# A graph layer with linear attention and experts: table rows in a new layout, stored from ScalarE's queue

## The chip, the cores and the metric

The kernel runs on one core of a Trainium2 chip. The metric is the device time of one execution in microseconds, the median of several runs.

## The reference

For 6250 nodes of width 256 a layer is computed in float32: a layer norm, to its result two branches side by side, and then a mixture of experts.

```python
xn = _layernorm(x)
# branch 1: attention weights from two gathered rows per node, 4 heads of 64
xt = (xn @ weight).reshape(-1, 4, 64)
alpha_l = einsum('ehd,hd->eh', xt[row], attn_l)      # row = src
alpha_r = einsum('ehd,hd->eh', xt[col], attn_r)      # col = dst
alpha = softmax(leaky_relu(alpha_l + alpha_r, 0.01), axis=1)
gnn = einsum('nh,nhd->nd', alpha[:n], xt[col[:n]])   # repeated 4 times over the width
# branch 2: q, k, v = xn @ Wqkv.T + b, 8 heads of 32; a second-order expansion of
# attention: sums over all nodes of kn*kn*v, kn*v and v, then one output per node
x = x + gnn + mix @ Wproj.T + bproj
# experts: top 1 of 8, capacity 977 rows each, y = relu(h @ w1 + b1) @ w2 + b2
x = x + ffn(_layernorm(x))
```

Only the first 6250 edges count, one per node.

## The kernel before

The program has three stages, each written as one function that returns a part for each engine's queue. The queues run in order, and every dependence is a semaphore by hand.

**Stage A, `build_a`: the nodes, in 50 tiles of 125.** For each tile t the x rows are loaded two tiles at a time, six ahead (L352); VectorE takes the statistics (tile t+4), ScalarE normalises (`xn`, tile t+2) and TensorE transposes (L519). ScalarE and VectorE split the transposed rows in a high and a low part (`xT_hi`, L466, and `xT_lo`, L614) so that three passes of float32r make one float32 product. `project` (L497) then makes three products: K with four columns `W_L` behind it into `p_k`, Q and V into `p_qv`, and the table row (256 columns of `weight` and four columns `W_R`) into the right half of `p_t`, behind the transposes. ScalarE's steps in a tile are: the copy of K and the wrap (L425, L429) with the eviction of the four `alr` columns between them (L427), `xn`, copies of q and v, squares, `std`, the eviction to `t_st` (L455), `norm` (L458), `xT_hi`. VectorE and GpSimd make the products of K with itself (`feat`, L585, L598 and L400), TensorE adds them up over all tiles in `p_acc` and `p_sum` (L561, L565, L570).

`t_st` has two halves. The sync queue stores tile t-1's half as 125 rows of 260 floats to `table` in memory (L359); ScalarE waits for the store of tile t-2 before it writes the half again (`s_tst`). The same queue stores two tiles of `alr` (L362, pieces of 16 B), in odd steps a blank of 328 rows to `slots` (L364, 24 of them in all, out of an SBUF tile of 82 partitions with two rows each, read twice), and in even steps issues the next x load.

Before the loop the weights are split too: `w_hi` on ScalarE (L471 to L479), `w_lo` on VectorE (L647 to L659), with the columns `W_R` and `W_L` made on VectorE from `attn_r` and `attn_l` (L641, L643). `s_whi` and `s_prep` count these steps.

**Stage B, `build_b`: 25 pairs of tiles.** GpSimd gathers, two pairs ahead, the `table` row of each node's `dst` and the 16 B of `alr_table` at its `src` (L833, L836). It may start when all stores and blanks of stage A have landed. TensorE, ScalarE and VectorE evaluate the expansion for the pair, project it, add the parts, norm the row and compute the gate of the experts; GpSimd scatters the finished rows to their places in `slots` (L816). The last three pairs have a tail written out by hand: `turn_rows`, `gate_rows` and `places` on TensorE, `turned_x` and `logits` on ScalarE, `part(...)` on VectorE. Both of the last gate inputs are turned into the one buffer `x_T`.

**Experts, `build_experts`.** Each of 8 experts has two halves of 492 rows, loaded from `slots` (L1599). The sync queue loads the next expert's `w1` (L1594), two row halves and `w2` (L1604) in that order. TensorE runs 18 warm-up products (L1688) while the first rows load.

Of the kernel before, what the change touches and what calls it, by code (L numbers as in the profile page):

```python
# [16 lines left out]
F32 = mybir.dt.float32  # L17
# [11 lines left out]
GH, GD = 4, 64  # L29
# [104 lines left out]
def build(nc, x, src, dst, wg, attn_l, attn_r, wqkvT, bqkv, wprojT, bproj, temp, gate_w, gate_b, w1, b1, w2, b2,  # L134
          consts, pair_sel, out, table, alr_table, slots):
# [3 lines left out]
    alr_v = alr_table.rearrange("(t p) d -> p t d", p=PT)  # L139

    with ExitStack() as whole:
# [12 lines left out]
        with ExitStack() as nodes:  # L154
            def keep(name, shape, dt=F32):
# [12 lines left out]
            xx = keep("xx", [128, G, 2, ND])  # L168
# [12 lines left out]
            sync_a, gpsimd_a, scalar_a, tensor_a, vector_a, sel_raw, acc_sb, x5, p_acc, p_sum = build_a(  # L181
                nc, sem, ExitStack(), x_v, src, dst, wg, attn_l, attn_r, wqkvT, bqkv, temp, consts, table_v, alr_v, slots,
                x_all, q_full, idx_all, cst, ident, rq, ones64, temp_p, sel, marks)
            sync_b, gpsimd_b, scalar_b, tensor_b, vector_b, bring, turn_first = build_b(
                nc, sem, ExitStack(), table, alr_table, out_v, slots, x_all, q_full, idx_all, cst, ident, coef, coef5, lin,
# [36 lines left out]
def build_a(nc, sem, scope, x_v, src, dst, wg, attn_l, attn_r, wqkvT, bqkv, temp, consts, table_v, alr_v,  # L222
            slots, x_all, q_full, idx_all, cst, ident, rq, ones64, temp_p, sel, marks):

    with scope:
# [44 lines left out]
        alr = sb("alr", [PT, TILES, GH])  # L270
        acc_sb = sq_full
        x5 = ext_full[:].rearrange("p s h d -> p (s h d)")[:, 0:G * H * ND].rearrange("p (g h i) -> p g h i", g=G, h=H)
# [18 lines left out]
        s_alr, s_kc, s_qc, s_v, s_xt = sem("s_alr"), sem("s_kc"), sem("s_qc"), sem("s_v"), sem("s_xt")  # L291
# [11 lines left out]
        XT0 = 2 * PT  # L303
# [18 lines left out]
        def attn_cols(a):  # L322

            return view(a[:, 0, W_R:W_R + 1], 0, [[WC, 2], [W_L - W_R, 2], [1, GH]])
# [4 lines left out]
        def sync_a(sp, bring):  # L329
# [19 lines left out]
            def step(t, u, div):  # L349
# [131 lines left out]
        def tensor_a(pe, turn_first):  # L481
# [4 lines left out]
            def project(to, u, c0, n, done, bias=None):  # L486

                passes = [(xT, w, k) for k in range(2) for xT, w in ((xT_hi, w_hi), (xT_hi, w_lo), (xT_lo, w_hi))]
                for i, (xT, w, k) in enumerate(passes):
                    last = i == len(passes) - 1  # L490
                    if last and bias:
                        at, width, first = bias
                        if first:
                            pe.wait_ge(s_whi, 3)
                            pe.wait_ge(s_prep, 8)
# [1347 lines left out]
```

## Time and profile before

| | |
|---|---|
| median of 3 runs | 1188.73 us (1187.99 to 1188.86) |
| profiled execution | 1182.9 us |
| its span | 1181.1 us |
| stage A / B / experts in it, about | 0 to 341 / 341 to 774 / 774 to 1181 us |
| PE busy | 1089.5 us (92%) |
| DVE / ACT / POOL busy | 859.2 / 728.1 / 620.0 us |
| DMA queue of the sync and ScalarE's engines | 16.3% + 0.3% of 16 engines |

The page gives the busy time of each engine, the chain of work that ended last, the costliest groups of instructions by line, and the DMA issues. The trace behind it answers for any stretch. PE is TensorE, DVE VectorE, ACT ScalarE, POOL GpSimd, and SPq and ACTq the queues of the sync engine and of ScalarE when they issue DMAs. A matmul's busy time is pipelined, so a full PE is not a PE at its peak. Idle time matters only where its end is on the chain.

### The profile page before, as it was taken

How to read it: one execution, taken by the hardware profiler on the slowest of the kernel's cores; microseconds unless marked ns; L12 is line 12 of the kernel's file. 1: busy time of each engine (PE TensorE's matmuls, PEld its weight loads, DVE VectorE, ACT ScalarE, POOL GpSimd, SP SyncE). 2: the span in 40 equal slices, each digit the busy share in tenths (PEclk: the TensorE clock that was granted, in tenths of full speed). 3: DMA queues.
4: the chain of work that ended last, by engine and by line, in shares of the span. 5: the costliest groups of instructions: out<-in, count | busy, mean ns of one | idle time of the engine just before them, and what ended most of it. 6: DMA issues, size and time to landing. Idle time of an engine off the chain costs nothing.

```text
span 1181.1 us, 29623 instructions
## 1 busy us (share of the span) xinstructions
PE 1089.5 (92%) x9917; PEld 841.8 (71%) x9917; DVE 859.2 (73%) x2235; ACT 728.1 (62%) x1515; POOL 620.0 (52%) x612
## 2 busy tenths in 40 slices
PE   4999899889999999999999999659999999999992
PEld 3666666566665767676666766459999998999992
DVE  6988888888875677777777777634777767777753
ACT  4555555555557777766776767336666666767662
POOL 4877677767776566666666665410124223322323
PEclk9999999999999999999999999869999999999996
DMA  4222222222311111212111114141233222332200
GB/s 115 68 65 66 64 68 65 66 64 71 89 44 36 34 46 50 54 47 53 50 44 48 47 46 134 54 113 41 70 72 106 86 72 79 102 84 71 73 15 17
DMA packets 72445, 76.45 MB, mean 65 GB/s; under 512 B 30023, under 2 KB 59336, under 8 KB 72255
## 3 DMA queue, kind: packets, MB, share of 16 engines
q1 hardware_dynamic: 45050, 55.90, 16.3%
q0 software_dynamic: 26896, 19.11, 6.9%
q10 hardware_dynamic: 432, 0.57, 0.3%
q8 instruction: 39, 0.64, 0.2%
q14 instruction: 28, 0.23, 0.1%
HBM read 42.29 MB, written 35.80 MB: 66 GB/s over the span
## 4 chain that ended last, share of the span: by engine, by line
PE 60%; DMA 29%; ACT 3%; DVE 3%; issue 3%; POOL 1%; SPq 0%; DVEq 0%; ACTq 0%; POOLq 0%
DMA table<-t_st 24%; PE p_o L1727 12%; PE p_h L1704 12%; PE p_y L1020 8%; PE p_sel L1004 7%; PE p_dp L1121 4%; DMA q_all<-in_w 3%; PE p_tr L1080 2%; PE p_y L1039 2%; PE p_dp L1053 2%; PE p_tr L1133 1%; PE p_x L1712 1%; PE p_dp L1063 1%; PE p_tr L1106 1%; DMA x_all<-in_x 1%
## 5 line engine op out<-in xcount | busy, mean ns | idle before, releaser
L1621 POOL DMA_INDIRECT out<-res,token x64 | 98.2, 1535 | 305.1 <-DVE res L1803 290.5
L854 ACT ACTIVATE sq<-p_sel 128x1000 f32<-128x1000 f32 x200 | 202.0, 1012 | 68.4 <-PE p_sel L1004 68.1
L400 POOL TENSOR_TENSOR feat<-qk_ext 125x544 f32<-125x544 f32 x150 | 179.2, 1224 | 48.4 <-ACT qk_ext L429 48.2
L1748 DVE TENSOR_TENSOR h_lo<-h,h_hi 128x492 fp32r<-128x492 f32 x128 | 85.0, 668 | 100.0 <-ACT h_hi L1648 99.5
L1727 PE MATMUL p_o<-w_hi,h_hi 128*123 128x256 f32 x512 | 146.1, 285 | 0.9 <-DVE h_lo L1748 0.9
L1727 PE MATMUL p_o<-w_hi,h_lo 128*123 128x256 f32 x512 | 143.8, 281 | 0.0
L1727 PE MATMUL p_o<-w_lo,h_hi 128*123 128x256 f32 x512 | 143.7, 281 | 0.0
L1644 ACT ACTIVATE h<-p_h,b_now 128x492 f32<-128x492 f32 x128 | 85.1, 665 | 76.9 <-PE p_h L1704 70.1
L585 DVE TENSOR_TENSOR feat<-p_k,qk_ext 125x2176 f32<-125x2176 f32 x50 | 121.2, 2425 | 13.3 <-ACT qk_ext L429 12.6
L561 PE MATMUL p_acc<-feat,v 125*32 125x512 f32 x800 | 106.1, 604 | 2.3 <-POOL kv L407 2.3
L1020 PE MATMUL p_y<-sq,coef 128*32 128x250 f32 x1600 | 105.3, 380 | 2.8 <-ACT sq L854 2.4
L1704 PE MATMUL p_h<-xTe_hi,w_hi 128*128 128x492 f32 x256 | 99.6, 389 | 1.6 <-DVE xTe_lo L1762 1.4
L1704 PE MATMUL p_h<-xTe_lo,w_hi 128*128 128x492 f32 x256 | 99.4, 388 | 0.0
L1004 PE MATMUL p_sel<-q_hlT,sel 64*128 64x250 f32 x800 | 99.2, 326 | 0.0
L1704 PE MATMUL p_h<-xTe_hi,w_lo 128*128 128x492 f32 x256 | 99.2, 388 | 0.0
L1727 PEld LDWEIGHTS p_o<-w_hi,h_hi 128*123 128x123 f32 x512 | 94.1, 184 | 6.6 <-issue 2.4
L1727 PEld LDWEIGHTS p_o<-w_lo,h_hi 128*123 128x123 f32 x512 | 94.2, 184 | 3.6
L1004 PEld LDWEIGHTS p_sel<-q_hlT,sel 64*128 64x128 f32 x800 | 59.5, 185 | 50.6 <-issue 45.5
L1727 PEld LDWEIGHTS p_o<-w_hi,h_lo 128*123 128x123 f32 x512 | 94.0, 184 | 0.0
L816 POOL DMA_INDIRECT slots<-row,slot x50 | 62.2, 1245 | 54.3 <-issue 52.5
L833 POOL DMA_INDIRECT rows<-table,idx x50 | 65.2, 1304 | 32.2 <-POOL idx L829 22.4
L1648 ACT ACTIVATE h_hi<-h 128x492 fp32r<-128x492 f32 x128 | 78.8, 616 | 4.1
(257 smaller groups left out, 2795.6 us busy)
## 6 DMA issues: line engine op xcount, KB each, us to landing
q_all<-in_w SPq DMA_DIRECT2D x16, 1024.0 KB, 12.9
slots<-blank SPq DMA_DIRECT2D x24, 334.4 KB
slot_rows<-slots SPq DMA_DIRECT2D x16, 501.6 KB
table<-t_st SPq DMA_DIRECT2D x50, 127.0 KB
out<-row SPq DMA_DIRECT2D x25, 250.0 KB
x_all<-in_x SPq DMA_DIRECT2D x22, 250.0 KB
out<-res,token POOLq DMA_INDIRECT x64, 5.2
q_all<-in_b SPq DMA_DIRECT2D x1, 984.0 KB
```

The costliest lines, as they stand in the source:

```text
L400: pool.tensor_tensor(products(u, h, h + 1), held_k(u, h, h + 1), shifted_k(u, h, h + 1), ALU.mult).then_inc(s_kkp, 1)
L561: pe.matmul(p_acc[g][q, :], v2[:, n, R * g + r, :], feat[:, n, R * g + r, 0:NF], start=first, stop=last, skip_group_check=True)
L585: dve.tensor_tensor(products(u, 0, R), raw_k(u, 0, R), shifted_k(u, 0, R), ALU.mult).then_inc(s_kk, 1)
L854: act.activation(sq[:, g, r:r + 2, 2 * h:2 * h + 2, :].rearrange("p r c n -> p r (c n)"), bank[:].rearrange("p (r n) -> p r n", r=2)[:, :, ...
L1004: mm = pe.matmul(bank[:, 512 * hp + c * NP:512 * hp + (c + 1) * NP], sel[rows_, hp * CH + 2 * h + c, :], q_hlT[rows_, p, b, :], start=True ...
L1020: mm = pe.matmul(p_y[g][q, 0:NP], coef[:, g, c, q], sq[:, g, r, c, :], start=g == 0 and c == 0, stop=g == 1 and c == CH - 1, skip_group_ch ...
L1621: pool.indirect_dma_start(out, bass.IndirectOffsetOnAxis(ap=token[:, (2 * p + b - 2) % 4, i:i + 1], axis=0), res[:, b, i, :], None, bounds ...
L1644: act.activation(h32[:, c % 4, :], p_h[c % 2][:, 0:HALF], ACT.Relu, bias=b1_now[:, p, c:c + 1]).then_inc(s_h32, 1)
L1648: act.activation(h_hi[:, c % 4, :], h32[:, c % 4, :], ACT.Copy).then_inc(s_hhi, 1)
L1704: mm = pe.matmul(p_h[c % 2][:, 0:HALF], w[:, p, kk, c * 128:(c + 1) * 128], x[:, b, kk, :], start=n == 0, stop=n == 5)
L1727: mm = pe.matmul(p_o[by][i // 2][0:SP_, (i % 2) * D:(i % 2 + 1) * D], a[:, cy % 4, i * SP_:(i + 1) * SP_], w[:, py, cy, :], start=cy == 0 ...
L1748: dve.tensor_tensor(h_lo[:, c % 4, :], h32[:, c % 4, :], h_hi[:, c % 4, :].bitcast(F32), ALU.subtract).then_inc(s_hlo, 1)
```

## The change

- A `table` row has 264 floats: four `W_L` columns, 256, four `W_R` columns. The K product is 256 wide. `alr`, its eviction, its store and `alr_table` are gone, and so are the waits on `s_alr`. Stage B gathers the 16 B of `src` out of `table` itself, as entry 66 x src of a view in pieces of four floats.
- The store of tile t is issued by ScalarE, behind `norm` of tile t.
- The blank tile keeps 82 partitions and has four rows on each; its store waits for the eviction of tile t-1.
- Before the loop, the order of the weight pieces and of the first tiles' statistics is another, and 9 spare products take the place of 7.
- `xx` lies in spare room of another tile.
- The tail of stage B counts the places of pair 22 first and turns the last pair into a buffer of its own (`q_fT`).
- The sync queue waits for both row halves of expert 0 before it loads `w1` of expert 1; 12 warm-up products in place of 18.

```diff
-TW = D + GH
+TW = D + 2 * GH
-W_XT, W_R, W_K, W_L = 2 * D, 3 * D, 3 * D + GH, 4 * D + GH
+W_L, W_XT, W_R, W_K = 2 * D, 2 * D + GH, 3 * D + GH, 3 * D + 2 * GH
...
-        BI_A, AGAIN = 2, 2
+        BI_A = 4
-        blank = sb("blank", [BLANK // (AGAIN * BI_A), BI_A, RW])
+        blank = sb("blank", [BLANK // BI_A, BI_A, RW])
...
-                if inside(t - 1, TILES):
+                if u == 1 and inside(t - 1, 2 * FILLS_A):
                     sp.wait_ge(s_xt, t)
-                    sp.dma_start(table_v[:, t - 1, :], t_st[:, 1 - u, :]).then_inc(s_tst[1 - u], 16)
-                if u == 0 and inside(t - 2, TILES):
-                    sp.wait_ge(s_alr, t)
-                    sp.dma_start(alr_v[:, bass.ds(t - 2, 2), :], alr[:, bass.ds(t - 2, 2), :]).then_inc(s_zero, 16)
-                if u == 1 and inside(t - 1, 2 * FILLS_A):
                     sp.dma_start(slots[bass.ds(t * (BLANK // 2) - BLANK // 2, BLANK), :]
-                                 .rearrange("(p r i) d -> p r i d", r=AGAIN, i=BI_A),
-                                 blank[:].unsqueeze(1).to_broadcast([BLANK // (AGAIN * BI_A), AGAIN, BI_A, RW])
-                                 ).then_inc(s_zero, 16)
+                                 .rearrange("(p i) d -> p i d", i=BI_A), blank[:]).then_inc(s_zero, 16)
...
-                    act.activation(alr[:, t, :], p_k[u][0:PT, D:D + GH], ACT.Copy).then_inc(s_alr, 1)
...
                     act.activation(norm[:, u, :], ssm[:, u, :], ACT.Sqrt).then_inc(s_norm, 1)
+                    act.wait_ge(s_xt, t + 1)
+                    act.dma_start(table_v[:, t, :], t_st[:, u, :]).then_inc(s_tst[u], 16)
...
-            act.activation(w_hi[:, :, W_K:W_K + D], w_raw[:, :, W_K:W_K + D], ACT.Copy).then_inc(s_whi, 1)
-            step(-1, 1, lambda d, n: (d - 1) // n)
+            step(-1, 1, lambda d, n: (d - 1) // n, ("xn",))
+            act.wait_ge(s_wk, 16)
+            act.activation(w_hi[:, :, W_K:W_K + D], w_raw[:, :, W_K:W_K + D], ACT.Copy).then_inc(s_whi, 1)
+            act.wait_ge(s_bias, 48)
+            act.activation(b_two[:], b_raw, ACT.Copy).then_inc(s_whi, 1)
+            step(-1, 1, lambda d, n: (d - 1) // n, ("rest",))
...
-                            alr_g[:, p, u, :], None, alr_table,
+                            alr_g[:, p, u, :], None, entries,
...
             routed(PAIR_N - 3)
-            turned_x(PAIR_N - 2, p_tr)
+            logits(GEV_P22, 1, 2, p_sel[0])
+            turned_x(PAIR_N - 2, p_tr, x_T)
+            turned_x(PAIR_N - 1, p_sel[1], q_fT[:, 1, :, :])
...
             pe.wait_ge(s_gev, PAIR_N - 2)
+            pe.wait_ge(s_sqd, PAIR_N * FILLS)
+            places(PAIR_N - 3, p_sel[0])
             turn_rows(PAIR_N - 2, p_tr)
...
-        WARM_UP = 18
+        WARM_UP = 12
...
+                    if isinstance(e, int) and e == 0:
+                        sp.wait_ge(s_rows[0], 16)
+                        sp.wait_ge(s_rows[1], 16)
```

## Rows read from the trace of the kernel before

**Rows 1.** The page: the chain that ended last, by line.
```profile
DMA table<-t_st 24%; PE p_o L1727 12%; PE p_h L1704 12%; PE p_y L1020 8%; PE p_sel L1004 7%; PE p_dp L1121 4%; DMA q_all<-in_w 3%; PE p_tr L1080 2%; PE p_y L1039 2%; PE p_dp L1053 2%; PE p_tr L1133 1%; PE p_x L1712 1%; PE p_dp L1063 1%; PE p_tr L1106 1%; DMA x_all<-in_x 1%
```
**Rows 2.** That chain in order of time: start, length in us, what.
```profile
41.26 12.38 DMA table<-t_st
...
289.20 12.58 DMA table<-t_st
```
**Rows 3.** ScalarE's timeline, tiles 2 and 3: start, length, instruction, [idle before <-releaser].
```profile
34.95 0.39 ACT L455 ACTIVATE t_st<-p_t 125x260 f32<-125x260 f32 x1
36.59 0.22 ACT L458 ACTIVATE norm<-ssm 125x16 f32<-125x16 f32 x1 [1.25 <-DVE ssm L593]
36.90 0.38 ACT L466 ACTIVATE xT_hi<-p_t 128x250 fp32r<-128x250 f32 x1
37.75 0.39 ACT L425 ACTIVATE qk_ext<-p_k 125x256 f32<-125x256 f32 x1 [0.47 <-PE p_k L497]
38.03 0.17 ACT L427 ACTIVATE alr<-p_k 125x4 f32<-125x4 f32 x1
...
40.70 0.38 ACT L455 ACTIVATE t_st<-p_t 125x260 f32<-125x260 f32 x1
```
**Rows 4.** The same timeline later, and at the last tile.
```profile
210.78 0.39 ACT L455 ACTIVATE t_st<-p_t 125x260 f32<-125x260 f32 x1 [2.57 <-DMA table<-t_st]
...
337.33 0.39 ACT L455 ACTIVATE t_st<-p_t 125x260 f32<-125x260 f32 x1 [1.83 <-DMA table<-t_st]
```
**Rows 5.** Twelve tiles: us, busy (count) PE, PEld, DVE, ACT, POOL; clock, DMA, GB/s.
```profile
132.10:210.60 78.50, 70.61 (x840) 48.72 (x840) 66.75 (x156) 42.79 (x144) 57.88 (x60) 1.00 0.22 66
```
**Rows 6.** The sync queue's timeline in the loop: start and length of each issue.
```profile
197.93 3.82 SPq L359 DMA_DIRECT2D table<-t_st  x1
...
203.75 3.33 SPq L359 DMA_DIRECT2D table<-t_st  x1
...
209.44 0.85 SPq L352 DMA_DIRECT2D x_all<-in_x  x1
```
**Rows 7.** DMA from 204.5 to 206 us: packets, and the share of 16 engines.
```profile
DMA packets 34, 0.07 MB, mean 47 GB/s; under 512 B 0, under 2 KB 0, under 8 KB 34
...
q1 hardware_dynamic: 34, 0.07, 13.0%
```
**Rows 8.** The same view from 783 to 789 us, where `slots` rows are loaded.
```profile
DMA packets 116, 0.47 MB, mean 79 GB/s; under 512 B 3, under 2 KB 3, under 8 KB 116
...
q1 hardware_dynamic: 116, 0.47, 19.1%
```
**Rows 9.** DMA issues: two groups (ns min/median/max), and one in ScalarE's timeline.
```profile
L359 SPq DMA_DIRECT2D table<-t_st x40: 274/3160/4166, 59.7 to 313.7; - x40
L364 SPq DMA_DIRECT2D slots<-blank x24: 709/903/1936, 25.2 to 324.8; - x24
1.16 0.47 ACTq L416 DMA_DIRECT2D qk_ext<-in_attn_r  x1
```
**Rows 10.** The start: VectorE's and GpSimd's timelines, and the chain.
```profile
19.04 1.23 DVE L656 TENSOR_TENSOR w_lo<-w_raw,w_hi 128x1024 fp32r<-128x1024 f32 x1
19.70 0.62 POOL L393 TENSOR_TENSOR temp_p<-temp_p 128x2 f32<-128x2 f32 x1 [14.48 <-DMA temp_p<-in_temp]
20.94 3.57 POOL L400 TENSOR_TENSOR feat<-qk_ext 125x544 f32<-125x544 f32 x3
28.54 1.00 PE p_acc L561 x8
```
**Rows 11.** The page's row of the scatters (mean ns), and the chain behind them.
```profile
L816 POOL DMA_INDIRECT slots<-row,slot x50 | 62.2, 1245 | 54.3 <-issue 52.5
774.29 10.71 DMA slot_rows<-slots
```
**Rows 12.** Expert 1's weights: the sync queue's issue, and ScalarE's first piece.
```profile
774.99 0.84 SPq L1594 DMA_DIRECT2D q_all<-in_w  x1
814.34 0.61 ACT L1666 ACTIVATE w_hi<-q_all 128x512 fp32r<-128x512 f32 x1
```

More of the change, by code:

```diff
@@ L134, in build @@
 def build(nc, x, src, dst, wg, attn_l, attn_r, wqkvT, bqkv, wprojT, bproj, temp, gate_w, gate_b, w1, b1, w2, b2,
-          consts, pair_sel, out, table, alr_table, slots):
+          consts, pair_sel, out, table, slots):
     x_v = x.rearrange("(t p) d -> p t d", p=PT)
@@ L302, in build_a @@
         BRING = 44
[L303 removed]
+        XT0 = 512 - TW
         KK = 3
@@ L418, in scalar_a, with step @@
             act.activation(norm[:, 0, 0:1], eps_t[:], ACT.Sqrt).then_inc(s_init, 1)
-            def step(t, u, div):
+            def step(t, u, div, parts=("xn", "rest")):
                 if inside(t, TILES):
@@ L430, in step @@
                                    ACT.Copy).then_inc(s_wrap, 1)
-                if inside(t + 2, TILES):
+                if "xn" in parts and inside(t + 2, TILES):
                     act.wait_ge(s_nmr, t + 3)
@@ L446, in step @@
                     act.activation(qk_sq[:, u, 0:D], q_all[:, t, :], ACT.Square).then_inc(s_sq, 1)
-                if inside(t + 3, TILES):
+                if "rest" in parts and inside(t + 3, TILES):
                     act.wait_ge(s_mv, t + 4)
@@ L461, in step @@
                     act.activation(sel[:].rearrange("p s m -> p (s m)"), sel_raw, ACT.Copy).then_inc(b_sel, 1)
-                if inside(t + 2, TILES):
+                if "rest" in parts and inside(t + 2, TILES):
                     act.wait_ge(s_tp, t + 3)
@@ L603, in step @@
                     dve.reciprocal(rq[:, t, :], norm[:, u, 0:H]).then_inc(s_qn, 1)
-                if inside(t + 3, TILES):
+                if "main" in parts and inside(t + 3, TILES):
                     dve.wait_ge(s_std, t + 4)
@@ L610, in step @@
                                       ALU.mult, ALU.mult).then_inc(s_nmr, 1)
-                if inside(t + 2, TILES):
+                if "main" in parts and inside(t + 2, TILES):
                     dve.wait_ge(s_hi, t + 3)
@@ L678, in ps @@
             return scope.enter_context(nc.psum_tensor(name, [128, 512 * banks], F32))
+        entries = table.rearrange("n (e g) -> (n e) g", g=GH)
         PAIR_N = TILES // 2
@@ L749, in build_b @@
         FILLS = len(ORDER)
-        GEV_G23, GEV_P22, GEV_G24, GEV_P23, GEV_P24 = range(PAIR_N - 1, PAIR_N + 4)
+        GEV_P22, GEV_G23, GEV_G24, GEV_P23, GEV_P24 = range(PAIR_N - 1, PAIR_N + 4)
         LOADS = 4 * 16
@@ L1495, in vector_b @@
             part(PAIR_N, "rows")
-            part(PAIR_N + 1, "rows")
             part(PAIR_N, "share")
             part(PAIR_N + 1, "place", GEV_P22)
+            part(PAIR_N + 1, "rows")
             part(PAIR_N + 1, "route", GEV_G23)
+            part(PAIR_N + 2, "route", GEV_G24)
             part(PAIR_N + 1, "share")
-            part(PAIR_N + 2, "route", GEV_G24)
             part(PAIR_N + 2, "place", GEV_P23)
@@ L1837 @@
     table = nc.dram_tensor("table", (N, TW), F32, kind="Internal").ap()
-    alr_table = nc.dram_tensor("alr_table", (N, GH), F32, kind="Internal").ap()
     slots = nc.dram_tensor("slots", (E * SLOTS, RW), F32, kind="Internal").ap()
-    build(nc, *args, out, table, alr_table, slots)
+    build(nc, *args, out, table, slots)
     r = launch(nc, [{"in_" + k: v for k, v in arrays.items()}], core_ids=[0])
```

106 lines of the change are left out of this document (50 added, 56 removed).

## The prediction

> **What bounds the kernel now.** I read the page's chain of work first, then the chain in order of time, then ScalarE's and the sync queue's timelines over the node stage, then the DMA view of single microseconds. The page puts 24% of the span on one transfer, the store of a tile's row into `table` [rows 1]. In order of time it is the same piece over and over: 21 pieces of 12 to 13 us, one per two tiles, from 41 us to 314 us [rows 2]. The reader should see what it holds up. `t_st` has two halves, so ScalarE may write tile t only when the store of tile t-2 has landed. In the first tiles nothing waits and tiles follow each other in 40.70 - 34.95 = 5.75 us [rows 3]. Later every second eviction sits idle for up to 2.57 us behind that store [rows 4]. From the eviction of tile 3 (40.70) to that of tile 49 (337.33) there are 46 tiles in 296.6 us, 6.45 us each [rows 3, 4]. What comes next behind this wait is TensorE: over 12 tiles it is busy 70.61 us, 5.88 a tile, VectorE 66.75, 5.56 a tile [rows 5]. So the floor of a tile is 5.75 to 5.88 us and the loop stands 0.6 to 0.7 us above it.
>
> Why does a store of 127 KB take 12.4 us? In a stretch where only blank rows move, the 16 engines are busy 13.0% of the time, that is 2.08 engines, with 34 packets of 2088 B in 1.5 us [rows 7]. So a blank store runs on two DMA engines, at 47 GB/s for both; its 342 KB take 7.3 us by this rate. The mean over the loop is 0.22 of 16, 3.5 engines [rows 5]: two that never rest and some that are half busy. The sync queue puts a table store, the small `alr` store, a table store, a blank and an `x_all` load into one queue per pair of tiles [rows 6], and on those two engines each waits for all before it. A pair takes about 13.1 us because the two engines need 13.1 us for its packets: 7.3 to 8 for the blank, the remaining 5.1 to 5.8 for the loads, the two table stores and `alr`. The wait on `t_st` is the symptom, the two engines are the bound.
>
> The Trainium skill, DMA: Bandwidth & Descriptors, section on why a DMA increments its semaphore by 16, says that a transfer is spread over the largest number of engines up to 16 that divides its slowest dimension: 2 for the 82 partitions of `blank`, 5 for 125. By that rule the trace agrees for the blank with 2.08 engines [rows 7].
>
> **The change, part by part.** First, the blank. It keeps its 82 partitions, so I expect it to stay on two engines, but its pieces grow from 2088 to 4176 B. The nearest row for pieces of 4176 B is the expert stage's row load: 113 such packets (116 less 3 small) in 6 us on 19.1% of 16, 3.06 engines, 79 GB/s, 26 per engine [rows 8], against 23.5 per engine now [rows 7]. 171 KB per engine then take 6.6 us, not 7.3. Bounds: nothing gained (7.3), or the full 0.7; it is a load from memory and the blank a store to it, so I take 0.7 and keep 0 for the range. Second, the `alr` store and its eviction go. 250 pieces of 16 B, 50 per engine if five share them, cost 0.5 us of those two engines: no row isolates this, so between 0 and 0.9, and I take 0.5. The pair then needs 13.1 - 0.7 - 0.5 = 11.9 us of the two engines, 5.95 a tile. The loads of `x_all` are asked six tiles ahead, so a lag of some 8 us over the loop is absorbed: 0.2 us a tile. That makes 5.75 to 5.95, at TensorE's floor.
>
> Third, the table stores move to ScalarE's queue. They no longer stand behind a blank and an x load. A store issued after `norm` (36.8) has until two tiles later minus the gap before, some 9 us, to land, against 12.4 now. On the two engines its 25 pieces per engine would take turns with the blank's 4176 B pieces, 25 x (0.05 + 0.16) = 5.3 us plus 2 us of latency. The wait on `t_st` falls away, and the next limit is TensorE, whose own wait for that eviction falls with it.
>
> Fourth, what it puts on ScalarE. Each tile gets one DMA issue between `norm` and `xT_hi`, and behind it are queued `xT_hi` of tile t+2 and the copy of K of tile t+1, for which VectorE's and GpSimd's products wait. From the end of `norm` (36.81) to the start of that copy (37.75) are 0.94 us, with `xT_hi` 0.38 in it [rows 3]; about 0.47 is free. Without `alr` (0.17 long, 0.14 in the pipeline) the loop K copy, product, sums, `norm` closes 0.14 sooner [rows 3]. So 0.61 us of issue is hidden; beyond it each 0.1 us costs 0.1 us a tile, 4.6 us in all. At 0.61 + 0.70 = 1.31 us it would eat the whole gain. What an issue costs ScalarE here no row shows under load. Bounds: 0.47 us in ScalarE's own issue at the start [rows 9], with nothing queued, and 3.16 us, the sync queue's median for this very store, up to 4.17, when its queue is full; its blank issues in the same congestion take 0.90 [rows 9]. ScalarE's queue would hold at most two short stores, so I take 0.7, between 0.47 and 0.90. That gives 5.75 + 0.09 = 5.84 us a tile, beside the 5.75 to 5.95 of the two engines.
> Loop: 46 x (6.45 - 5.84) = 28 us saved.
>
> Fifth, the sync queue. It keeps x loads and blanks. The blank now waits for the eviction of the tile before; queued behind it is only the next `x_all` load, which is wanted four tiles later. Free.
>
> Sixth, the start. VectorE's last piece for Q and V ends at 20.27 [rows 10] and TensorE starts on them at 20.41. The new order brings the attention columns ahead of the third tile's statistics and the biases ahead of the split of Q and V, so this may come 2 to 3 us sooner. But `temp_p` lands at 19.70 and GpSimd's first products start at 20.94 as before [rows 10], busy for 3.57 us, and two shorter steps follow before the first tile can be summed: 26 us or so, against 28.54 now [rows 10]. The gain is at most 2.8; I take 2.3, bounds 0 and 2.8.
>
> Seventh, between the stages. GpSimd may gather only when all stores and blanks have landed. Blanks are now spread over the shorter loop and may end late: cost 0 to 5 us, I take 1. `xx` only changes its place and the gather of 16 B entries has the same pieces from `table`: nothing.
>
> Eighth, the end of the attention stage. The second gate input no longer waits for `x_T` to be free, and the places of pair 22 are counted first, so its scatters leave GpSimd before the last two pairs come. The last six scatters leave GpSimd one behind the other, 1.25 us each and an issue gap [rows 11]; two of them are then out of the way: worth 0 to 2, I take 1.1.
>
> Ninth, expert 0. Its row load takes 10.71 us from issue [rows 11], on three engines, 41 pieces each, 6.5 us by the rate of rows 8. During it 1 MB of expert 1's `w1` moves too, issued at 774.99 [rows 12]. The new wait holds `w1` until both row loads are in. Then the first should land in about 8.4 us: 2.3 saved, bounds 0 and 3.5. Behind that wait on the sync queue stand `w1`, two row loads and `w2` of expert 1. They would start at 787 or so, and the first piece of `w1` is wanted at 814.34 [rows 12]: covered by 27 us, more than twice what the row load takes. Six fewer warm-up products lie in that wait: nothing.
>
> Sum: -28 - 2.3 + 1 - 1.1 - 2.3 = -32.7 us. The profiled execution took 1182.9 us (span 1181.1), 5.8 below the median of the three runs, 1188.73. So 1150 in its terms and 1156.0 in those of the median.
>
> **The rivals.** A: ScalarE is blocked by its issues, and the kernel is slower. Place: the issue after `norm`, behind a DMA front end that still works on the sync queue's x load and blank. Price: 3.16 us instead of 0.7. If one of the two stores of a pair meets it, a tile takes 5.75 + (3.16 - 0.61)/2 = 7.03 us, 0.58 above today, 46 x 0.58 = +27 and with the 5 us from elsewhere +22: 1211. It decides from a mean of 1.31 us on. For it: the sync queue's table issues do last that long although the instruction alone takes 0.27. Against it: those come third and fourth in a full queue, while x and blank issues stay at 0.85 to 0.90 in the same congestion [rows 6, 9]; and with no gain left there is less backlog to be blocked by.
> B: the two engines stay the bound and 4176 B pieces bring nothing. The pair needs 12.6 us, 6.3 a tile, less the absorbed 0.2: 6.1 to 6.3. The loop gives 7 to 16, with the rest 12 to 21: about 1172. The wait would then sit on `x_all` loads, not on `t_st`. For it: 22% busy hides two engines at their limit; against: rows 8. The Trainium skill, same page, section Issuing engines are not separate DMA queues, says that transfers of different issuers share the same 16 engines and that spreading them saves only issue time. By that rule the move alone gives nothing, and B is what it would leave; the trace so far agrees only in that two engines are full.
> C: the new pair is free of the wait but the issue is 0.9 to 1.2 us: 6.04 to 6.34 a tile, 1165 to 1179.
>
> **How the numbers follow.** Forecast 0.50, 1149 to 1162, with 1156.0. B 0.15, C 0.13, both up to 1186. A 0.17, from 1191 up to 1215. The remaining 0.05 is a draw in which an issue of 1.3 us eats the gain. Faster than by 0.2% (2.4 us, about what a measurement can tell from no change) is 0.78, same 0.05, slower 0.17. The range for 8 in 10 runs from 1148 to 1188, leaving out most of A and some of the best cases (all bounds at their good end: 32 + 2.8 + 2 + 3.5 = 40, 1148).
>
> **What would show it.** Right: evictions of `t_st` 5.8 us apart with no idle time behind the DMA; the table store gone from the chain, PE lines in its place; ScalarE's issue under 0.9 us; blank packets of 4176 B on 13% of the engines; the first row load at 8 to 9 us. Wrong: ScalarE's DMA issues of 2 us and more and K copies that come late (A), idle statistics behind `x_all` (B), a GpSimd wait of several us for the blanks before the first gather.

## The result, and the profile after

The changed kernel takes 1148.39 us (median of 4 runs, 1147.08 to 1153.96) against 1188.36 us before (4 runs, 1186.75 to 1188.86): ratio 0.9685, 95% interval 0.965 to 0.9721. Its profiled execution took 1153.96 us (span 1152.2), 5.6 above its median, while that of before lay 5.8 below the median. So the traces show 28.9 us of a gain that the medians put at 40. Two more executions of the changed kernel stand on record beside the four, at 1155.80 and 1150.65 us.

The page of after, busy time and the chain that ended last, by line (compare rows 1):

```profile
PE 1086.4 (94%) x9909; PEld 840.0 (73%) x9909; DVE 852.4 (74%) x2236; ACT 727.8 (63%) x1465; POOL 621.6 (54%) x612
...
PE 82%; DVE 6%; DMA 6%; ACT 2%; issue 2%; POOL 1%; ACTq 0%; DVEq 0%; SPq 0%; POOLq 0%
PE p_o L1726 13%; PE p_h L1703 13%; PE p_y L1016 8%; PE p_acc L554 8%; PE p_sel L1000 7%; PE p_qv L491 6%; PE p_dp L1117 4%; PE p_t L491 3%; PE p_k L491 3%; DMA q_all<-in_w 3%; PE p_tr L1076 2%; PE p_y L1035 2%; PE p_dp L1049 2%; PE p_tr L1129 1%; PE p_t L513 1%
```

The table store has left this list, and the projections of the node stage (p_qv, p_t, p_k) and p_acc stand in it. ScalarE's timeline of after, tiles 2 and 3 and the last one (compare rows 3 and 4):

```profile
34.19 0.39 ACT L446 ACTIVATE t_st<-p_t 125x264 f32<-125x264 f32 x1 [1.12 <-DMA table<-t_st]
35.09 0.22 ACT L449 ACTIVATE norm<-ssm 125x16 f32<-125x16 f32 x1 [0.51 <-DVE ssm L585]
35.09 0.27 ACTq L451 DMA_DIRECT2D table<-t_st  x1
35.49 0.38 ACT L459 ACTIVATE xT_hi<-p_t 128x250 fp32r<-128x250 f32 x1 [0.18 <-issue]
...
38.97 0.39 ACT L446 ACTIVATE t_st<-p_t 125x264 f32<-125x264 f32 x1
...
302.68 0.39 ACT L446 ACTIVATE t_st<-p_t 125x264 f32<-125x264 f32 x1
```

The DMA issue behind `norm` takes 0.27 us. From the eviction of tile 3 (38.97) to that of tile 49 (302.68) the 46 tiles take 263.7 us, 5.73 each, against 296.6 and 6.45 before: 32.9 us. TensorE is the bound over the same stretch as rows 5; columns as there:

```profile
132.10:210.60 78.50, 78.42 (x956) 55.69 (x948) 72.42 (x182) 48.98 (x151) 65.67 (x70) 1.00 0.22 74
```

The view of one tile, `t_st`, gives the loop in one line: first and last start of its 50 evictions, and what they waited for. Before, and then after:

```profile
L455 ACT ACTIVATE t_st<-p_t x50: 379/387/390, 24.4 to 337.3; 125x260 f32<-125x260 f32 x50
L359 SPq DMA_DIRECT2D table<-t_st x50: 268/2734/4166, 24.9 to 337.7; - x50
its engine sat idle before it (us, times) until:
  DMA table<-t_st: 45.3, 23
```

```profile
L446 ACT ACTIVATE t_st<-p_t x50: 385/390/396, 22.5 to 302.7; 125x264 f32<-125x264 f32 x50
L451 ACTq DMA_DIRECT2D table<-t_st x50: 268/269/561, 23.4 to 304.1; - x50
its engine sat idle before it (us, times) until:
  DMA table<-t_st: 6.3, 11
```

I call last minus first the loop: 312.9 us before, 280.2 after. It is the measure below. The three groups of experiments ran on three chips, on which the kernel before took 1188.4, 1182.2 and 1181.6 us, and the changed kernel itself ran only with the first group. So medians are compared within a group, and loops, read from the traces, across them.

The rest of the trace, after less before: the eviction of tile 3 comes 1.73 us sooner (38.97, 40.70), and the loop adds 32.92. From the last eviction to that of `s_two` 1.8 are given back (337.33 to 346.89, and 302.68 to 314.01). From there to the last scatter's issue (346.89 to 769.90, and 314.01 to 742.19) it is 5.2 us longer. The wait from the issue of expert 0's rows to its first `p_h` falls by 1.4 (15.45 to 14.06), and the experts are the same. Together 29.1, against 28.9 between the spans.

### The profile page after: what moved, and what is told of

It is laid out like the page before. It is cut to its first block, busy times and chain, and to the rows that moved or that the text cites. A ratio compares the mean times of both kernels' runs of the same rounds, so it can differ in the third digit from the quotient of the medians.

```text
span 1152.2 us, 29366 instructions
## 1 busy us (share of the span) xinstructions
PE 1086.4 (94%) x9909; PEld 840.0 (73%) x9909; DVE 852.4 (74%) x2236; ACT 727.8 (63%) x1465; POOL 621.6 (54%) x612
## 4 chain that ended last, share of the span: by engine, by line
PE 82%; DVE 6%; DMA 6%; ACT 2%; issue 2%; POOL 1%; ACTq 0%; DVEq 0%; SPq 0%; POOLq 0%
PE p_o L1726 13%; PE p_h L1703 13%; PE p_y L1016 8%; PE p_acc L554 8%; PE p_sel L1000 7%; PE p_qv L491 6%; PE p_dp L1117 4%; PE p_t L491 3%; PE p_k L491 3%; DMA q_all<-in_w 3%; PE p_tr L1076 2%; PE p_y L1035 2%; PE p_dp L1049 2%; PE p_tr L1129 1%; PE p_t L513 1%
```

## The experiments

**Group one: the parts of the change.** Theory 1 is the prediction's: the two DMA engines that carry the blank are the bound. Theory 2 is its rival: what matters is the place of the table store behind other transfers in the sync queue.

The change, with the table stores back on the sync queue:
```diff
-                    act.wait_ge(s_xt, t + 1)
-                    act.dma_start(table_v[:, t, :], t_st[:, u, :]).then_inc(s_tst[u], 16)
...
+                if inside(t - 1, TILES):
+                    sp.wait_ge(s_xt, t)
+                    sp.dma_start(table_v[:, t - 1, :], t_st[:, 1 - u, :]).then_inc(s_tst[1 - u], 16)
```


> The changed kernel with the table stores back on the sync queue, everything else as changed. Theory 1 (two DMA engines are the bound, the queue matters little): the pair of tiles needs about 11.9 us of them, a tile takes 5.95 us in place of 5.73, and the kernel about 1158 us. Theory 2 (what held the loop was that a store stands behind a blank and an x load in one queue): stores still land after 11 us or more, ScalarE waits for them in every second tile, 6.2 to 6.4 us a tile, 1170 to 1180 us.

Measured 1149.05 us (1148.3 to 1152.99), ratio 0.969 [0.9659, 0.9721], loop 279.8. Its rows in the view of `t_st`:
```profile
L448 ACT ACTIVATE t_st<-p_t x50: 381/388/394, 22.7 to 302.5; 125x264 f32<-125x264 f32 x50
L358 SPq DMA_DIRECT2D table<-t_st x50: 262/263/1100, 23.1 to 302.9; - x50
```
No eviction waits for a store, and the sync queue's issue of it falls from a median of 2.73 us to 0.26 although it stays where it was. In the finished kernel the part named in the change's title is worth nothing. Both theories missed this size: theory 1 had 1158 us, theory 2 1170 to 1180.

The change with the old blank, 164 pieces of 2088 B:
```diff
-        BI_A = 4
+        BI_A, AGAIN = 2, 2
```


> The changed kernel with the blanks in pieces of 2088 B again (82 partitions, two rows each, read twice). Theory 1: the two engines need some 0.7 us more per pair of tiles, 12.0 to 12.6 us, and a tile takes 5.9 to 6.2 us: 5 to 20 us more than the changed kernel. Theory 2: the stores go past the blanks in their own queue, nothing waits for a blank, no change (within 3 us of 1148).

1150.86 us (1149.33 to 1151.54), ratio 0.9695 [0.9668, 0.9721], loop 279.8. Also nothing that shows in the loop. That is what theory 2 expected; theory 1 had 5 to 20 us more. Why it can be so although the two engines carry more is worked out behind the table of loops.

The kernel before, with only its table stores on ScalarE's queue (the blank's store then waits for the eviction itself, as in the change):
```diff
-                    sp.dma_start(table_v[:, t - 1, :], t_st[:, 1 - u, :]).then_inc(s_tst[1 - u], 16)
...
+                    act.dma_start(table_v[:, t, :], t_st[:, u, :]).then_inc(s_tst[u], 16)
```


> The kernel before with one thing changed: table stores issued by ScalarE behind norm (and the blank waits for the eviction, as in the change). Theory 1: the two engines still need about 13 us per pair of tiles; less some 8 us that the x loads' lead absorbs, the kernel takes 1175 to 1186 us and the wait turns up at the x loads. Theory 2: the wait on the stores goes, 5.75 to 5.9 us a tile, 1156 to 1163 us.

1180.04 us (1176.51 to 1183.65, 10 runs), ratio 0.9937 [0.9918, 0.9956], loop 305.3. The wait for the store goes (0.4 us in all) and another comes. All engines' waits between 30 and 331 us, two of its lines:
```profile
engine line waited for: us in total, times, longest us
ACT norm L456 <- DVE ssm L593: 93.8, 48, 2.6
...
DVE stats L626 <- DMA x_all<-in_x: 20.4, 16, 2.3
```
The statistics now wait for `x_all`, as rival B had it. The old queue's work is still there; only what starves has changed. Theory 1 had 1175 to 1186 us here, theory 2 1156 to 1163.

The kernel before, with the blank from 8 partitions, one row on each, read 41 times, so that it runs on more engines (the DMA share rises from 0.22 to 0.40). Its pieces are also half as long, 328 of 1044 B:
```diff
-        blank = sb("blank", [BLANK // (AGAIN * BI_A), BI_A, RW])
+        BP = 8
...
+        blank = sb("blank", [BP, 1, RW])
```


> The kernel before with the blank out of 8 partitions, 41 rows each, in pieces of 1044 B. If the slowest dimension sets how many DMA engines work (82 gives 2, 8 gives 8), each of eight engines gets 41 pieces, some 2 us in place of 7.3 on two. Theory 1: the two busiest engines then need 8 us a pair, the loop falls to TensorE's 5.75 us a tile, all else as before: about 1156 us. Theory 2 (the order in the queue): the stores stand behind a blank that is gone in 2 us, the same 1156. If neither holds and small pieces are the cost (328 pieces for 164): no gain or a loss, 1188 or more.

1153.94 us (1151.49 to 1154.65), ratio 0.9716 [0.9689, 0.9744], loop 280.7, no wait of `t_st` for DMA. One edit that moves no store and removes none gives nearly the whole gain. Take load off the two engines and the loop falls to TensorE's floor. This run doesn't choose between the theories, for both had put it at 1156: a blank that is gone sooner also frees the queue behind it. It does show that pieces of 1044 B, twice as many, are no loss when more engines share them.

**Group two: the small store.** If neither the move nor the larger pieces is needed, the third part, the `alr` store's removal, must be enough. It is put back alone, 250 pieces of 16 B per pair of tiles, without the eviction and the TensorE columns that belonged to it. First with the table stores on the sync queue:
```diff
+                if u == 0 and inside(t - 2, TILES):
+                    sp.wait_ge(s_xt, t)
+                    sp.dma_start(alr_table.rearrange("(t p) d -> p t d", p=PT)[:, bass.ds(t - 2, 2), :],
+                                 x_all[:, bass.ds(t - 2, 2), 0:GH]).then_inc(s_old, 16)
```


> The changed kernel with the table stores on the sync engine's queue (as in the run that gave 1149.05) and, once per pair of tiles, a store of 250 pieces of 16 B on the same queue at the old place of the alr store (the data are 4 columns of x_all, already loaded; no eviction, no TensorE columns and no wait of ScalarE is added). Theory 3, the alr store alone is what made the old loop slow: about 24 us come back, 1170 to 1180, with sync-queue issues of 3 us and a wait of t_st for its store of 1 to 3 us in every second tile. Theory 1, the two engines that carry the blank are the bound and alr is 0.5 us (at most 0.9) of them per pair: the run without it stands at 11.5 us a pair, so at most 0.9 x 23 = 21 us and by the value taken 0.5 x 23 = 11 us: about 1160. Theory 4, the old loop's loss came from the eviction of alr by ScalarE and the TensorE columns behind it, not from the store: no change, 1148 to 1152.

1169.79 us (1167.29 to 1171.04), ratio 0.9887 [0.9864, 0.991], loop 296.8. A transfer of 4 KB per pair lengthens the loop by 17.0 us (279.8 without it), more than the 11 that theory 1's value gave and less than its limit of 21; theory 4, that the store costs nothing, is out:
```profile
L454 ACT ACTIVATE t_st<-p_t x50: 384/390/394, 22.3 to 319.1; 125x264 f32<-125x264 f32 x50
L359 SPq DMA_DIRECT2D table<-t_st x50: 262/1898/3467, 22.7 to 319.5; - x50
its engine sat idle before it (us, times) until:
  DMA table<-t_st: 29.5, 20
```
The long issues of the table store are back too. So they are a sign of a full queue, and no property of the store.

The same bytes in 125 pieces of 32 B:
```diff
-                                 x_all[:, bass.ds(t - 2, 2), 0:GH]).then_inc(s_old, 16)
+                                 x_all[:, bass.ds(t - 2, 1), 0:2 * GH]).then_inc(s_old, 16)
```


> As the kernel with the tiny store, but its 4000 B go in 125 pieces of 32 B instead of 250 of 16 B (8 columns of one tile of x_all per pair). If the count of pieces sets the cost, about half of what the 250 pieces cost: 1160 to 1165. If the bytes or the mere presence of one more transfer set it, the same as with 250 pieces. If only pieces under some size between 16 and 32 B are dear, close to 1149.

1156.4 us (1155.97 to 1157.39), ratio 0.978 [0.9761, 0.9798], loop 284.4. Equal bytes and half the pieces: 12.4 us less of loop than with 250. The count of pieces sets the cost, not the bytes.

250 pieces again, with the table stores on ScalarE's queue (the changed kernel plus the small store):

```diff
+                if u == 0 and inside(t - 2, TILES):
+                    sp.wait_ge(s_xt, t)
+                    sp.dma_start(alr_table.rearrange("(t p) d -> p t d", p=PT)[:, bass.ds(t - 2, 2), :],
+                                 x_all[:, bass.ds(t - 2, 2), 0:GH]).then_inc(s_old, 16)
```


> The changed kernel as it is, table stores on ScalarE's queue, plus the same tiny store of 250 pieces of 16 B per pair on the sync queue. Theory 3: the table stores no longer stand behind the tiny store in a queue, but the engines are the same; 1155 to 1180, with the idle time on statistics behind x_all, as in the kernel before with only its stores moved (1180). If it stays at 1149 to 1153, the move to ScalarE's queue is a cure for the tiny store and the two parts of the change overlap: either alone would do. Theory 1: 1160.

1156.84 us (1155.73 to 1158.51), ratio 0.9788 [0.9769, 0.9806], loop 287.2: 9.6 us less than with the stores on the sync queue. Here the move does help. `t_st` still waits 11.2 us for its store, and between 30 and 300 us the statistics wait 7.1 for `x_all`.

The changed kernel with the blank on 8 engines:

```diff
+        BP = 8
...
-        blank = sb("blank", [BLANK // BI_A, BI_A, RW])
+        blank = sb("blank", [BP, 1, RW])
```


> The changed kernel with the blank fill from 8 partitions (41 rows of 1044 B each, spread on 8 engines) in place of 82 pieces of 4176 B from 82 partitions on 2 engines. TensorE is busy all the time in the loop already, so by every theory nothing is left to gain there: 1147 to 1151. If the small pieces load the shared queues as they did in the kernel before with the same blank (1153.9 with alr), it may be 1 to 3 us slower.

1156.37 us (1154.67 to 1158.61), ratio 0.9783 [0.976, 0.9807], loop 286.2: 6.0 us longer than the changed kernel's, where 1 to 3 had been the most expected.
```profile
L447 ACT ACTIVATE t_st<-p_t x50: 385/388/392, 22.5 to 308.7; 125x264 f32<-125x264 f32 x50
L452 ACTq DMA_DIRECT2D table<-t_st x50: 267/269/552, 23.4 to 310.1; - x50
its engine sat idle before it (us, times) until:
  DMA table<-t_st: 14.5, 11
```
The table store is late again. Two things could make it so: from ScalarE it leaves 1.25 us after its eviction begins (median; 0.55 from the sync queue in the kernel before with this blank), and it now shares all of its engines with pieces of 1044 B. That the kernel before, with the same blank and the stores on the sync queue, had no such wait fits both; the cause stays open.

**Group three: the old queue rebuilt, and two prices.** The changed kernel with all of the old DMA work on the sync queue: table stores, blank of 2088 B pieces, small store. Only the small store's data differ (columns of `x_all`, no eviction).
```diff
+        BI_A, AGAIN = 2, 2
...
+                    sp.dma_start(table_v[:, t - 1, :], t_st[:, 1 - u, :]).then_inc(s_tst[1 - u], 16)
...
+                                 x_all[:, bass.ds(t - 2, 2), 0:GH]).then_inc(s_old, 16)
```


> The changed kernel with all three old loads of the sync queue back: table stores on the sync queue, the blank in 164 pieces of 2088 B, and the tiny store of 250 pieces of 16 B (data from x_all, so no eviction by ScalarE, no extra TensorE columns and no wait for them). The loop from the first to the last eviction of t_st took 312.9 us before, 296.8 with the tiny store and pieces of 4176 B. Theory 1 corrected (two engines are the bound; a pair of tiles costs them 0.66 us more with the small blank pieces and at least 1.35 us more with the tiny store): the whole old loop comes back, 311 to 314 us, ratio to the kernel before about 1.00, no less than 0.997. Rival: the 16 us between 312.9 and 296.8 came from alr's eviction on ScalarE and the columns and waits that it put on TensorE; then the loop stays at 297 to 300 and the ratio at 0.989.

1179.66 us (1178.26 to 1182.37, 10 runs), ratio 0.9991 [0.9976, 1.0005], loop 308.5. The DMA work alone brings back 28.3 of the 32.7 us between the two loops. The last 4.4 are left, by subtraction and across two chips, for the eviction of `alr`, its columns and its waits, which this kernel doesn't have; no run has them alone, and on this chip the medians of the two kernels can't be told apart. I had expected a loop of 311 to 314.
```profile
L456 ACT ACTIVATE t_st<-p_t x50: 383/389/392, 22.4 to 330.9; 125x264 f32<-125x264 f32 x50
L359 SPq DMA_DIRECT2D table<-t_st x50: 269/2868/4033, 22.9 to 331.3; - x50
```

The same without the small store:

```diff
-                    sp.dma_start(alr_table.rearrange("(t p) d -> p t d", p=PT)[:, bass.ds(t - 2, 2), :],
-                                 x_all[:, bass.ds(t - 2, 2), 0:GH]).then_inc(s_old, 16)
```


> The same without the tiny store: table stores on the sync queue and the blank in pieces of 2088 B; start, attention stage, tail and expert 0 as in the changed kernel. Theory 1 corrected: 12.77 us per pair less at least 1.35 is 11.4, at TensorE's floor: loop 280 to 283 us, ratio 0.967 to 0.971, so removing the tiny store alone is enough. If the move to ScalarE's queue hides a backlog of the small pieces (as it hid 8 to 10 us where the tiny store was there), the loop comes out 5 to 10 us longer, 285 to 290, ratio 0.974 to 0.978.

1160.15 us (1157.55 to 1161.82), ratio 0.982 [0.9789, 0.9851], loop 288.0, with 20.6 us of waits for the table store. With the stores on ScalarE's queue the same transfers gave 279.8, so here the move hides 8.2 us. Theory 1 had 280 to 283 without it, so removing the small store alone is not enough.

What ScalarE can carry: two further DMA issues of 16 B each behind every table store.
```diff
+                    for n in range(2):
+                        act.dma_start(spare_rows[n:n + 1, bass.ds(t, 1), :], cst[0:1, 0:4].unsqueeze(1)
+                                      ).then_inc(s_two_more, 16)
```


> The changed kernel with two further DMA issues of 16 B each on ScalarE behind every table store, so three in place of one per tile, to price what ScalarE can take before a tile gets longer. The prediction said that 0.61 us of issue per tile is hidden and each 0.1 us beyond it costs 0.1 us per tile. An issue now takes 0.27 us: three are 0.81, and 0.2 us x 46 tiles = 9 us, loop 289 us, ratio about 0.977. If ScalarE has more room than that, the loop stays at 280 to 282, ratio 0.969; if the tiny pieces themselves cost the queue (2 per tile against 250 per pair in the runs with the tiny store), that is under 1 us.

1225.13 us (1221.29 to 1228.23), ratio 1.0381 [1.0349, 1.0413], loop 353.5, which is 1.50 us more per tile where I had expected 0.2. The view of `spare_rows`, ScalarE's timeline in two tiles, and the sync queue's ahead of the first of them:
```profile
L455 ACTq DMA_DIRECT2D spare_rows<-cst x100: 233/324/2015, 23.8 to 378.3; - x100
```
```profile
153.27 0.22 ACT L451 ACTIVATE norm<-ssm 125x16 f32<-125x16 f32 x1 [1.66 <-DVE ssm L590]
153.41 0.27 ACTq L453 DMA_DIRECT2D table<-t_st  x1
153.84 3.07 ACTq L455 DMA_DIRECT2D spare_rows<-cst  x2
157.03 0.38 ACT L464 ACTIVATE xT_hi<-p_t 128x250 fp32r<-128x250 f32 x1 [3.54 <-PE p_t L496]
...
161.89 0.27 ACTq L453 DMA_DIRECT2D table<-t_st  x1
162.33 0.62 ACTq L455 DMA_DIRECT2D spare_rows<-cst  x2
163.07 0.38 ACT L464 ACTIVATE xT_hi<-p_t 128x250 fp32r<-128x250 f32 x1 [1.10 <-issue]
```
```profile
151.81 0.25 SPq L359 DMA_DIRECT2D slots<-blank  x1
152.70 0.29 SPq L352 DMA_DIRECT2D x_all<-in_x  x1
```
The first issue takes 0.27 us (median), the two behind it 0.62 in one tile and 3.07 in another. The long ones are not spread at random: from 60 to 290 us they come in every second tile, and each time the sync queue has issued a blank some 2.1 us and an `x_all` load 1.2 us before. In the tiles between, with nothing from the sync queue for 9 us, three issues in a row take their 0.23 to 0.27 each. The sync queue's own issues stay at 0.25 to 0.29. So it takes both: several issues in a row on ScalarE, and the sync queue's transfers just before. That is the place that rival A named, and it makes the kernel 3.8% slower than before; the change, with one issue per tile, stays clear of it. No run has the three issues without the blank, so the part of the blank in it is read from this order alone.

The changed kernel without the sync engine's wait for expert 0's rows, and with 18 warm-up products:
```diff
-                        sp.wait_ge(s_rows[0], 16)
-                        sp.wait_ge(s_rows[1], 16)
```


> The changed kernel without the sync engine's wait for the first two row loads of expert 0 ahead of expert 1's weights, and with 18 warm-up products as before. Prediction: the row load of expert 0 takes 10.7 us instead of 8.4 when expert 1's w1 moves beside it, so 2.3 us longer (bounds 0 to 3.5). By the trace of the changed kernel the load took 9.3 us against 10.7: 1.4 us, ratio 0.9695 to 0.971. A rival: that 1.4 us is a draw of the two executions, and the load takes 9.3 without the wait too: no change.

1154.42 us (1153.5 to 1155.14), ratio 0.9771 [0.9745, 0.9798]. The ratio can't be set beside 0.9685 from another chip, for the effect sought is a fifth of the difference. The chains can: up to the issue of the rows the two traces run alike (746.60 and 746.59). The load without the wait, and then with it:
```profile
746.60 10.41 DMA slot_rows<-slots
```
```profile
746.59 9.32 DMA slot_rows<-slots
```
With the wait it was 9.08 in the kernel with stores on the sync queue, and 8.96 to 9.51 in all ten traces of the new layout that have it. So the wait is worth 0.9 to 1.5 us.

## Why the prediction was right, and where its steps were not

The loops, in us:

| loop | table stores on the sync queue | on ScalarE's queue |
|---|---|---|
| small store, blank of 2088 B | 308.5 (312.9 with `alr` evicted) | 305.3 (`alr` evicted) |
| small store, blank of 4176 B | 296.8 | 287.2 |
| small store of half the pieces, 4176 B | 284.4 | not run |
| no small store, blank of 2088 B | 288.0 | 279.8 |
| no small store, blank of 4176 B | 279.8 | 280.2 |

These loops are taken from the first eviction to the last, and the first tiles run at TensorE's pace in every kernel, before a backlog has built up. The pace behind them is read from the starts of the evictions of tiles 24 and 44, ten pairs apart, in us a pair:

| pace | table stores on the sync queue | on ScalarE's queue |
|---|---|---|
| small store, blank of 2088 B | 12.94 (13.04 with `alr` evicted) | 12.91 (`alr` evicted) |
| small store, blank of 4176 B | 12.40 | 12.32 (tiles 32 to 44) |
| small store of half the pieces, 4176 B | 11.77 | not run |
| no small store, blank of 2088 B | 11.94 | 11.46 |
| no small store, blank of 4176 B | 11.46 | 11.52 |

**The bound: right.** 279.8 to 280.7 is a floor that four kernels share; 280.2 / 24.5 pairs is 11.44 us a pair, and TensorE is busy 78.42 of 78.50 us in it. Above the floor, with the stores on the sync queue, the pace follows the load of the two engines: 12.94 with everything, 12.40 with larger pieces in the blank, 11.94 without the small store. Both together would give 11.40, and the kernel with both runs at the floor, 11.46. That the two terms add up is therefore not contradicted, but the floor hides whether they do.

Moving the stores leaves the pace alone and puts off its onset. In the kernel before with only its stores moved, tiles 4, 16, 24 and 44:
```profile
47.44 0.39 ACT L453 ACTIVATE t_st<-p_t 125x260 f32<-125x260 f32 x1
...
117.04 0.39 ACT L453 ACTIVATE t_st<-p_t 125x260 f32<-125x260 f32 x1 [0.27 <-DMA table<-t_st]
...
169.07 0.38 ACT L453 ACTIVATE t_st<-p_t 125x260 f32<-125x260 f32 x1
...
298.20 0.38 ACT L453 ACTIVATE t_st<-p_t 125x260 f32<-125x260 f32 x1
```
That is 11.60 us a pair up to tile 16, near the floor, and 12.91 from tile 24 on, against 13.04 with the stores in their old place. By an estimate from these paces it runs ahead of the two engines for some 8 pairs, by 1.4 us each, before something has to wait: 11 to 12 us. The changed kernel with the old blank runs ahead by only 11.94 - 11.46 = 0.48 a pair, 11.5 us in 24 pairs, so its loop ends about where the waiting would begin. By this estimate the larger pieces looked free only because the loop is short; no run has a longer one. The move looked free because the two other parts reach the floor without it. The small store did not look free: put back into the finished kernel it costs 7.0 us (287.2 against 280.2).

The Trainium skill, DMA: Bandwidth & Descriptors, Queues, rings and completion order, says that SP and ACT each own a row of rings on the same 16 engines, and that an engine takes turns between the rows at the granularity of packets. The traces agree in the direction: with the engines overloaded (small store, 4176 B) a table store on the other row comes sooner, 287.2 against 296.8, and `x_all` late in its place.

**The blank: mechanism right, size too large.** Predicted 0.7 us per pair (bounds 0 and 0.7). Measured 12.94 - 12.40 = 0.54 in pace; over the whole loop (308.5 - 296.8) / 24.5 = 0.48.

**The small store: much too small, and its bound too.** Predicted 0.5 us per pair (0 and 0.9), taken off a need of 13.1, which is a pace. Measured 12.94 - 11.94 = 1.00 in pace; over the whole loop (308.5 - 288.0) / 24.5 = 0.83. With half the pieces the pace falls by 12.40 - 11.77 = 0.63. It was the larger of the two parts, and I treated it as the smaller. Together the two take 1.54 us a pair off where 1.2 was predicted. The floor takes no note of the surplus, so this error cost the forecast nothing.

**The move of the stores: the step that failed.** The prediction let the wait on `t_st` fall away because the stores leave the sync queue. They do not have to: 279.8 with them there, 280.2 without, 1149.05 and 1148.39 us. The first two steps had already taken the load under TensorE's floor. Where they have not, the move gains 9.6 us (296.8 to 287.2), 8.2 (288.0 to 279.8) and, with `alr` evicted, 7.6 (312.9 to 305.3). The paces show what this amount is: a backlog borrowed once, and no rate, as the prediction had put it for `x_all`, asked six tiles ahead ("a lag of some 8 us"). It also sets a limit to the rule in rival B that the move alone gives nothing: by the loop it gave 7.6 us, and the ratio of that kernel to the one before, 0.9937, is clear of 1. Rival B's sign, idle time behind `x_all`, is what that kernel shows. Its price did not come: it was for the change with nothing gained from the larger pieces, a loop 7 to 16 us shorter, and the changed kernel with the old blank has one 33.1 us shorter.

**ScalarE's issue: mis-sized.** Taken at 0.7 us, measured 0.27, below the bound of 0.47 that I had read from the start. All of it lies in the 0.61 us that was said to be hidden, so a tile costs 5.73 us and not 5.84: 46 x 0.11 = 5 us, just the difference between the 28 predicted for the loop and the 32.9 measured. The hidden part agrees roughly with the kernel with three issues: idle time ahead of `xT_hi` goes from 15.4 to 104.3 us, 1.78 more per tile, and a tile grows by 1.50 (loop 353.5 against 280.2, over 49 steps). 0.28 is absorbed, where 0.61 - 0.27 = 0.34 was left by the prediction.

**The start: 2.3 predicted, 1.7 to 2.5 found.** TensorE's first piece for Q and V:
```profile
17.86 0.76 PE L491 MATMUL p_qv<-w_hi,xT_hi 128*125 128x512 f32 x1 [3.14 <-DVE w_lo L650]
```
It was at 20.41 before. Of the 2.55 us 1.98 are left at the first eviction of `t_st` (22.46) and 1.73 at tile 3; GpSimd's products begin at 20.49 instead of 20.94 [rows 10].

**Between the stages and in the attention stage: far too small.** Predicted +1 for the blanks and nothing for the new places of `xx` and the gathered entries. The two traces differ by 7.0 us here (1.8 and 5.2), with the tail's gain of 1.0 already taken off. It is not the blanks: in the trace of after GpSimd waits for no DMA ahead of its first gather. Why the 1.8 between the last eviction and `s_two` are lost stays open.

Of the 5.2, 3.2 come before the first row of the stage, which is 35.5 us behind `s_two` against 32.3. Part is the clock: in the first 20 us behind `s_two` the granted clock is 0.85 in this execution, 6.8 us of them at 1.2 GHz, and 1.00 in that of before. The columns are those of rows 5:
```profile
314.00:334.00 20.00, 17.22 (x154) 11.22 (x154) 13.44 (x28) 13.73 (x19) 12.52 (x13) 0.85 0.12 27
```
Part is one step of VectorE on the way to its half of `s_two`, before and then after:
```profile
346.05 0.61 DVE L1461 SCALAR_TENSOR_TENSOR gram<-sums,temp_p,cst 128x128 f32<-128x128 f32 x2
```
```profile
313.17 2.56 DVE L1457 SCALAR_TENSOR_TENSOR gram<-sums,temp_p,cst 128x128 f32<-128x128 f32 x2
```
The other traces tell the two apart. With neither it is 32.1 us from ScalarE's half of `s_two` to the first row (blank in small pieces, small store with stores on ScalarE's queue, and the kernel before with its stores moved), with VectorE late alone 32.9 (changed kernel, blank on 8 engines), with 6.8 us of low clock alone 34.7 (three kernels, one of them built on the old one), and with both 35.1 to 35.5 (four kernels). So the clock is worth 2.6 and the late step 0.8. Low clock shows with either layout; the late step shows in five of the eleven kernels of the new layout and in none of the three of the old, and what makes it late stays open.

The rest, 3.0 us, is no accident of one execution. From the first to the last statistics of a row, before and after:
```profile
L1320 DVE BATCH_NORM_STATS2 st<-row x50: 407/414/427, 379.2 to 752.8; 125x6 f32<-125x256 f32 x50
```
```profile
L1316 DVE BATCH_NORM_STATS2 st<-row x50: 407/413/428, 349.5 to 726.1; 125x6 f32<-125x256 f32 x50
```
373.6 and 376.6. The two other kernels built on the old one show 372.6 and 373.8, the ten others built on the new one 374.9 to 378.1. Some 3 us are lost in the attention stage, and which of the moves costs them wasn't tried.

**The tail and expert 0.** From the last statistics to the issue of expert 0's rows: 21.5 us before, 20.5 after, so 1.0 against 1.1 predicted. The row load gained 0.9 to 1.5 where 2.3 was taken (bounds 0 and 3.5); the weights that now wait for it are covered, as predicted, and the experts take the same time.

**The sum.** 32.7 predicted. By the traces 34.6 up to the last eviction of `t_st`, 7.0 given back, 1.4 gained at expert 0: 29, and 28.9 between the spans, which is 3.8 less than forecast. The medians say 40, which is 7.3 more, and no trace shows the 11 us between. The profiled execution of before, 1182.9 us, is shorter than all 13 executions of that kernel on the first group's chip (1184.72 to 1191.78) and lies within those on the two others (1181.38 to 1185.46, 1177.02 to 1183.20); that of after, with a granted clock of 0.971, is among the longest of its kernel, where the others show 0.972 to 0.976. On the third group's chip the changed kernel without the wait for expert 0's rows is 27.2 us faster than the kernel before (1181.62, 1154.42), and the wait adds about 1: that is the gain of the traces, not that of the medians. So the gain differs between chips by more than the forecast missed, and why stays open.

The issue, taken at 2.6 times its size, explains 5 us of loop and not where the median fell: the 7 us that the forecast missed between the loop and the tail outweigh it in the traces. 1148.39 lies at the low edge of the range and just under the 1149 to 1162 that had a chance of 0.50. The mechanism that set the loop is shown by the runs. That the total came this near is partly luck, for errors of either sign met in it. No rival came about; the block of rival A came with three issues per tile.

## What to carry to other kernels

When a store is late, count the pieces of everything that shares its DMA engines before moving it: 4 KB in 250 pieces cost more of this loop than making the 334 KB transfer's pieces half as long. Test the parts of such a change against the old kernel and not only against the new one: from the new one two of the three could be taken out for nothing, one because the next bound was near and one because the loop ended in time. Read the pace late in a loop, not only its mean. And moving an issue to a compute engine was cheap once per tile and ruinous three times; it bought a fixed backlog, not a rate.

## What the runs showed that I had not expected

- A DMA issue on ScalarE takes 0.27 us when it is alone. The second and third in a row take 0.23 too in every second tile, and up to 2.0 in the tiles where the sync queue has just issued a blank and an `x_all` load, with 19% of the DMA engines busy between 132 and 211 us (against 22% in the changed kernel).
- A long issue on the sync queue shows a full queue: the median for the same table store was 2.73 us, 1.90 with the larger blank pieces and the small store, 0.28 without the small store, 0.26 with neither. A short issue does not show the opposite: at the median of 0.28 `t_st` still waited 20.6 us for its stores.
- Spreading the blank over 8 engines gives 32 us to the kernel before (loop 280.7) and takes 6 from the changed one (286.2).
